# Score maxima of attention on both halves of the array, from copies with exchanged heads

## What was changed

The high queries and half of the high keys of pairs 1, 2 and 3 are copied by DMA, from SBUF to SBUF, so that each head's copy lies on the partitions of the other head; the copies take room in buffers that are unused at the time. The second matmul of a tile of maxima (keys 512 to 1,023) reads the copies, and so lies on the other 64 rows of the array than the first. Pair 0 stays as it was. The four copies of a pair are issued by SyncE. In `values`, the first unit's wait for the values now asks at each tile for the part that it reads. No engine's list is changed.

```diff
+    swapped = [None, *(xo[:, p, :].bitcast(F16)[:, 0:3 * HALF] for p in (2, 3)),
+               qk[:, 0, :, :].rearrange("p s n -> p (s n)")[:, 0:3 * HALF]]
...
+        def swap_heads(p):
+
+            sp.wait_ge(S["qh_ready"], 2 * (p + 1))
+            for hh in range(2):
+                to, a = seat(1 - hh), seat(hh)
+                sp.dma_start(swapped[p][to, 0:N], qk[a, p, QH, :]).then_inc(swap_in[p], 16)
+                sp.dma_start(swapped[p][to, N:], qk[a, p, KH, half(1)]).then_inc(swap_in[p], 16)
+
+        swap_heads(1)
+        swap_heads(2)
         next_bias(2)
+        swap_heads(3)
         load_weights(0)
         next_bias(3)
...
+            if n == 0 and p > 0:
+                pe.wait_ge(swap_in[p], 64)
             for e in range(2):
-                last = nc.tensor.matmul(buf[:, half(e)], qk[seat(hh), p, QH, at:at + P], qk[seat(hh), p, KH, half(e)],
-                                        start=True, stop=True)
+                if e == 0 or p == 0:
+                    queries, keys = qk[seat(hh), p, QH, at:at + P], qk[seat(hh), p, KH, half(e)]
+                else:
+                    queries, keys = swapped[p][seat(1 - hh), at:at + P], swapped[p][seat(1 - hh), N:]
+                last = nc.tensor.matmul(buf[:, half(e)], queries, keys, start=True, stop=True)
             last.then_inc(done, 1)
...
-                    read(pe, ("v", NT // 2 - 1))
                 if u >= 2:
                     pe.wait_ge(S["osb_ready"], u - 1)
+            if u == 0:
+                read(pe, ("v", j // 2))
```

More of the change, by code:

```diff
@@ L303, in program @@
     bias_in = [sem(f"bias_in{p}") for p in range(PAIRS)]
+    swap_in = [sem(f"swap_in{p}") for p in range(PAIRS)]
     max_in = [sem(f"max_in{i}") for i in range(2)]
```

## The program it belongs to

```python
qkv = (tokens @ qkv_w + qkv_b).reshape(b, n, 3, 8, 48)         # tokens = layer-normed x
attn = einsum('bhnd,bhmd->bhnm', q * 48 ** -0.5, k) + relative_bias(h, w, mlp...)   # bias: 8 x n x n
out = einsum('bhnm,bhmd->bhnd', softmax(attn), v) @ proj_w + proj_b
x = x + out
t = t + bitlinear(gelu(bitlinear(layernorm(t), W1, b1)), W2, b2)
# bitlinear: weights are signs of (W - mean of its group); outputs scaled by the largest magnitude and clipped
```

## Baseline

| what | us |
|---|---|
| times, median of the runs | 360.99 |
| profiled execution, its time | 360.44 |
| its span, slowest core | 358.6 |
| TensorE busy | 313.8 |
| VectorE busy | 274.4 |
| ScalarE busy | 195.4 |
| loads of the bias, share of the chain that ended last | 12% |

### One profiled run, no edit

How to read it: one execution, slowest core, us unless ns; L and a number is a source line. 1 busy time by engine, 2 the same in 40 slices (tenths; PEclk the granted TensorE clock), 3 DMA queues, 4 the chain that set the end, 5 groups by cost and what they waited for, 6 DMA issues and landing times.

```text
span 358.6 us, 4560 instructions; the slowest of 8 cores (355.6 to 358.6 us)
## 1 busy us (share of the span) xinstructions
PE 313.8 (88%) x1720; PEld 126.0 (35%) x1720; DVE 274.4 (77%) x405; ACT 195.4 (54%) x254; POOL 105.1 (29%) x96
## 2 busy tenths in 40 slices
PE   0559968999999998999899999789999999999960
PEld 0117323442332331232232333134355554544450
DVE  6987777769668676887899889744818776599956
ACT  3646330164454374566688777886562565597030
POOL 6805520022022022088902888164002010000001
PEclk9995998999999999899999999999989999999995
DMA  5919999100000793804973700000000000000004
GB/s 152 242 17 226 238 211 195 7 0 1 2 0 1 163 206 70 260 6 94 206 138 92 240 3 0 1 2 2 0 0 2 0 2 0 1 3 0 0 2 175
DMA packets 11942, 26.51 MB, mean 74 GB/s; under 512 B 6864, under 2 KB 8912, under 8 KB 10896
## 3 DMA queue, kind: packets, MB, share of 16 engines
q1 hardware_dynamic: 9472, 23.96, 28.3%
q10 hardware_dynamic: 2448, 2.26, 2.8%
HBM read 24.47 MB, written 1.70 MB: 73 GB/s over the span
## 4 chain that ended last, share of the span: by engine, by line
PE 61%; DMA 14%; DVE 11%; ACT 7%; issue 4%; SPq 2%; ACTq 1%; DVEq 0%
DMA bias<-tab 12%; PE acc L701 10%; PE ring L796 9%; PE ring L768 9%; PE ring L685 7%; PE ring L635 6%; PE ring L748 5%; PE ring L667 4%; PE ring L655 4%; PE acc L592 2%; DMA bias<-L_conv_mlp_b 2%; DVE ring L1072 2%; ACT xn L923 2%; ACT zp L885 2%; DVE zp L1079 2%
## 5 line engine op out<-in xcount | busy, mean ns | idle before, releaser
L1072 DVE CUSTOM_DVE_ANT_1 ring<-ring,bias 128x1024 f32<-128x1024 f32 x64 | 77.6, 1238 | 11.5 <-PE ring L667 8.6
L885 ACT ACTIVATE zp<-zp 128x1024 f32<-128x1024 f32 x64 | 66.0, 1048 | 24.2 <-DVE zp L1079 11.2
L701 PE MATMUL acc<-zp,v 128*64 128x512 f32 x256 | 69.3, 623 | 2.2 <-ACT zp L885 2.2
L569 POOL TENSOR_TENSOR zp<-zp,bias 128x1024 f32<-128x1024 f32 x16 | 37.8, 2365 | 108.0 <-ACT zp L878 108.0
L1079 DVE TENSOR_TENSOR zp<-ring,bias 128x1024 f32<-128x1024 f32 x48 | 57.7, 1218 | 10.8 <-PE ring L685 9.7
L685 PE MATMUL ring<-qk 64*128 64x512 f16 x384 | 53.1, 382 | 0.5 <-DVE zp L1079 0.2
L667 PE MATMUL ring<-qk 64*128 64x512 f16 x128 | 35.2, 380 | 7.1 <-DVE cm L1072 2.5
L635 PE MATMUL ring<-xn,room 128*128 128x512 f16 x144 | 34.2, 386 | 0.7 <-DVE xn L373 0.7
L768 PE MATMUL ring<-xn,room 128*128 128x512 f16 x144 | 31.7, 379 | 0.0
L685 PEld LDWEIGHTS ring<-qk 64*128 64x128 f16 x384 | 16.7, 94 | 38.0 <-issue 13.4
L878 ACT ACTIVATE zp<-ring 128x1024 f32<-128x1024 f32 x16 | 16.4, 1022 | 18.7 <-PE ring L685 17.0
(11 more groups left out here) (149 smaller groups left out, 423.0 us busy)
## 6 DMA issues: line engine op xcount, KB each, us to landing
bias<-tab SPq DMA_DIRECT2D x14, 952.0 KB, 18.4
room<-L_ffn_W SPq DMA_DIRECT2D x2, 2304.0 KB, 11.0
bias<-tab ACTq DMA_DIRECT2D x2, 952.0 KB, 16.1
room<-L_conv_qkv_w SPq DMA_DIRECT2D x1, 1728.0 KB, 12.5
t<-x SPq DMA_DIRECT2D x3, 512.0 KB, 6.7
out<-t SPq DMA_DIRECT2D x5, 256.0 KB, 2.2
qk<-L_conv_proj_w SPq DMA_DIRECT2D x2, 288.0 KB, 4.8
qk<-ct ACTq DMA_DIRECT2D x16, 1.0 KB
```

The source lines that it names most:

```text
L569: nc.gpsimd.tensor_tensor(scores, scores, score_bias(u, j), ALU.add).then_inc(S["pool_added"], 1)
L701: last = nc.tensor.matmul(acc[SEAT * hh:SEAT * (hh + 1), f, :], v[:, j, 2 * p + hh, :], zp[:, (u * NT + j) % Z, hh, :], start=first, stop= ...
L885: nc.scalar.activation(probs(u, j), probs(u, j), ACT.Exp, scale=SCALE).then_inc(S["p_ready"], 1)
L1072: nc.vector.tensor_tensor_reduce(out=image(buf[:, :]), in0=image(buf[:, :]), in1=max_bias(u, hh, i), scale=1.0, scalar=-3.0e38, op0=ALU.ad ...
```

## Timing with the edit

The edit hardly moved the run time (-0.47%).

The changed kernel took 359.52 us, the median of 20 runs, against 360.91 us before; the ratio of the runs is 0.9953, with a 95% interval of 0.9936 to 0.9970. That is 1.7 us (0.0047 x 361), where 4 were forecast. Runs in which one die ran at a lower clock are left out of all comparisons.

A forecast was written before the change was run, and what follows sets the result against it. TensorE was taken to set the pace, except at two waits for bias loads. Savings of 1.5 and 1.5 us ahead of the loads and 1 us after the second sum to 4 us off 360.99: 357.0 us, range 353.5 to 360.5.

The forecast's parts named there:

- The fourth microsecond: Fifteen tiles of maxima after the fourth pair's bias load: 1 us saved, since ScalarE and VectorE lead the chain later.
- Two matmuls on opposite halves run side by side, and a stretch of maxima loses 0.2 us; 8 us of TensorE's time in all: Maxima of pairs 1 to 3: 0.2 us less for each of about 40 stretches, 8 us of TensorE time.
- What is saved behind the issue of a bias load becomes idle time: Units 3 and 5: what their maxima save behind the issue of the loads adds to TensorE's idle 1.6 and 1.1 us.
- Ahead of the two loads, 1.5 us each: Nine tiles of maxima ahead of each issue of the third and fourth pairs' bias loads: 1.5 us saved each time.
- Another 1 us from the tiles behind the second load: Fifteen tiles of maxima after the fourth pair's bias load: 1 us more saved.
- The copies cost up to 2 us in the weights' load, off the path: Pair 3's copies follow the third bias and delay the first layer's weights by perhaps 2 us.
- Slower than before is a danger of 363 us: Delayed weights hold up folding and VectorE's row sums, so unit 5 and the last bias run late: about 363 us; slower 0.05.
- the first two terms: Maxima ahead of the issues of the third and fourth pairs' bias loads: 1.5 us and 1.5 us saved.

## Afterwards

### Why the prediction was half right

**The main cause.** The kernel became 0.47% faster (1.7 us of 361, where 4 were forecast) because the maxima ahead of the two late loads of bias got shorter, nearly as forecast: 2.6 us of 3.0 arrived at the first maximum of unit 6, in the mean of the cores. The fourth microsecond, from units 6 and 7, did not come; they took 0.3 us more (39.0 instead of 38.7). There VectorE cannot leave its second row sums before GpSimd, which folds the weights for them, has ended its work: the multiplication behind these sums ends 0.02 to 0.04 us after an addition of bias on GpSimd, in every core of both kernels, and in the changed one, where VectorE came to it earlier, it took 1.99 us instead of 1.73. With pair 3 left as it was, the kernel was no slower (ratio 0.9935, 0.9911 to 0.9958, against 0.9953, 0.9936 to 0.9970).

- *Two matmuls on opposite halves run side by side, and a stretch of maxima loses 0.2 us; 8 us of TensorE's time in all.* Right. Seven stretches of maxima decide the time from the first maximum of unit 2 to that of unit 3. Six of them lost about 0.21 us each, 1.29 us together; the last of unit 2, of two tiles, kept its 0.54 us. TensorE's busy time fell by 7.2 us in the median of the cores. The two matmuls of a tile start within 0.01 us of each other in the timeline. The Trainium skill, "TensorE: Matmul & The Clock Gate", Part 3 (Packing small matmuls), states that matmuls on different row groups run at the same time, with starts about 4 ns apart; the trace agrees.
- *What is saved behind the issue of a bias load becomes idle time.* Right for the third bias: between the first and the last maximum of unit 3 the changed kernel saved 0.84 us, and its wait for the load grew by 1.07 us.
- *Ahead of the two loads, 1.5 us each.* Nearly right: the third load was issued 1.29 us earlier, counted from the first maximum of unit 2, and the fourth 1.49 us earlier, counted from that of unit 4. Right in part by luck for the second: the forecast has the kernel hang on the fourth load, which it read from the slowest core. In five of the eight cores of the kernel before it was TensorE, and not the load, that the first maximum of unit 6 waited for. The changed kernel gave 0.84 us back at the row sums of unit 5, where VectorE now waited 0.6 us for GpSimd's last fold, and got 0.87 us back by the first maximum of unit 6. With TensorE kept busy at its waits in both kernels, the way from the first maximum of unit 4 to that of unit 6 fell by 1.5 us in the mean of the cores. So the wait for the folds, which stands on the slowest core's chain, is no net loss there. The forecast named the place as a danger, for another reason: it feared that the copies would delay the weights. Without the copies the stretch is as long (9.44 us).
- *Another 1 us from the tiles behind the second load.* Wrong, and this is the step that failed. TensorE's busy time between the first maximum of unit 6 and the last of unit 7 fell from 37.35 to 35.26 us, but the stretch took 39.0 instead of 38.7 us. GpSimd's addition of bias ahead of its folds, which waits for ScalarE, starts 14.1 us after the first maximum of unit 6 instead of 13.9 us; the folds and VectorE's second row sums follow it as before. With GpSimd's folds cut to at most 24 columns in both kernels, the multiplication behind the second row sums took 0.26 us, and the change shortened the stretch by 0.47 us (37.12 to 36.65).
- *The copies cost up to 2 us in the weights' load, off the path.* Right that they do not decide: without them the kernel took 358.81 us, not clearly different from 359.52.
- *Slower than before is a danger of 363 us.* Did not come: GpSimd began its folds right behind its own addition of bias and did not wait for the weights.
- *A term that was not in the sum: TensorE's clock.* In the profiled runs the clock was at half (1.2 of 2.4 GHz) for a while near 172 us, after TensorE had waited for the group sums, in five of eight cores before and six changed. Keeping TensorE busy there removed it and made both kernels faster by about the same third of a per cent, so it costs both and does not account for the missing gain. With the folds cut short the lower clock came in the changed kernel alone. Without the loads of the third and fourth bias as well, it cut the gain between the first maximum of unit 2 and the last maximum from 4.1 us, in the cores at full clock, to 2.7 us in the others.

What stays open: 0.4 us of the first two terms, and the time outside these stretches. In the mean of the profiled cores the first maximum of unit 2 came 0.6 us later than before, and the time behind the last maximum fell by 0.2 us, with no work of the maxima changed there. The change's other part, the finer wait for the values in unit 0, was not tried by itself. With short folds the time gained 1.3 us more (within 1.1 us either way), of which the timelines show 0.5 us.

### What to carry to other kernels

A saving on the busiest engine counts only in the stretches in which that engine decides; split the kernel at the points where engines meet (a load's landing, a row sum that another engine prepares) and judge each stretch by its own rows. Ask of each meeting point which of the other engines arrives next. A wait need not show as idle time: VectorE stood idle for nothing at the row sums before, but a multiplication of 0.22 us took 1.88 us there, until GpSimd had ended. Read the chain of several cores, since a wait that decides in the slowest may not decide in the others. The idle time that a faster engine leaves behind can cost once more, if TensorE's clock falls in it.

### What the runs showed of the hardware

- **A small VectorE operation beside GpSimd.** The multiplication of 128x60 elements behind the row sums took 1.88 us before and 2.03 us in the changed kernel, while GpSimd was adding bias in SBUF (2.37 us an operation); with short folds, where GpSimd was idle at that moment, it took 0.22 us. In all cores it ended about 0.1 us after GpSimd's operation. The Trainium skill, "SBUF — State Buffer", section "SBUF: two separate sides", states that a VectorE operation with two SBUF inputs and a GpSimd operation hold a shared pair of ports exclusively, so that the later one waits; the trace agrees: 1.7 to 1.8 us of these 2 are waiting, by the difference to 0.22 us.
- **The clock falls after short idle times.** In the changed kernel a core whose TensorE had stood 1.79 us waiting for the third bias, and one that had stood 2.13 us, went to half clock (granted 0.89 from 130 to 145 us); others with waits of 1.77 to 2.17 us at the same place kept the full clock (1.00). One such fall cost about 1.6 us: from the first maximum of unit 4 to the third of unit 5 the cores that had it took 26.2 us, the others 24.65.
- **Copies from SBUF to SBUF across partitions** of 128 KB landed 2.3 us after their issue on an idle queue, and 3.8 to 5.1 us after it behind the bias load (pair 3's, by core).
